# Queries and keys of two attentions projected with (dimension, head) on the rows and moved to the heads' rows by transfers, not by TensorE transposes

## What was changed

Attention A: one matmul each for queries and keys with the weights as the stationary operand gives rows (dimension, head) and columns tokens. DVE adds the bias and splits both into three bf16 tiles (`thirds`), and twelve transfers lay those into the six parts of `qTa` and `kTa`. A_split and A_turn go; the values are projected in a step of their own, A_v.

Attention B: for each group of four heads two matmuls give the two halves of the rope part, each with 32 dimensions x 4 heads on the rows and 256 tokens on the columns. DVE multiplies both halves by (cos, -sin) and by (sin, cos) tables, POOL adds the products, and two transfers per group bring the halves to the heads' rows of `qT` and `kwT`. The part without rope has steps of its own (B_qn, B_wn), which ACT copies out as it does B_kn. B_qT and B_wT go. The host gives the weights in the order that this needs. The list ORDER is new. The mean over tokens in the gate moves from the matrix `mean_of` into the scale of the exponential.

```diff
+    B_krope B_q:0 B_rank B_qn:0 B_v:0 B_v:1 B_vw:0 A_norm B_krT B_out A_xT B_kn:0 F1_norm A_qk F1_xT F1_h:0
+    B_max1:0 B_qn:1 B_kn:1 B_pos B_max1:1 B_max1:2 B_q:1 A_max:0 B_vw:1 A_max:1 B_q:2 A_max:2 B_w:0 A_max:3
+    B_max1:3 B_keep F1_h:1 A_max:4 F1_h:2 B_sel A_max:5 A_max:6 A_v A_max:7 A_max:8 B_q:3 B_wn:0 A_max:9
+    A_max:10 A_max:11 B_max1:4 B_wn:1 A_m B_max1:5 F1_out B_max1:6 A_t:0 A_t:1 B_gate B_max1:7 A_t:2 B_max1:8
+    A_t:3 B_max1:9 A_t:4 B_max1:10 A_t:5 B_max1:11 B_w:1 A_t:6 B_m1 A_pv:0 B_max3:0 A_t:7 B_max3:1 A_t:8 B_ks
+    A_t:9 B_max3:2 B_w:2 B_t1:0 B_t1:1 B_ksT B_soft B_t1:2 A_t:10 B_max3:3 B_vs A_t:11 B_max3:4 B_t1:3 A_pv:1
+    B_pv1:0 B_max3:5 B_t1:4 B_max3:6 B_t1:5 B_w:3 A_o B_t1:6 B_pv1:1 B_t1:7 A_yT B_s2T:0 A_out B_max3:7 F0_norm
+    B_t1:8 B_s2T:1 B_pv1:2 B_t1:9 F0_xT B_max3:8 B_max3:9 F0_h:0 B_t1:10 B_max3:10 B_max3:11 F0_h:1 F0_h:2
+    B_t1:11 B_m3 B_s2:0 B_s2:1 B_pv1:3 B_n2:0 F0_out B_t3:0 B_t3:1 B_t3:2 B_t3:3 B_t3:4 B_n2:1 B_t3:5 B_t3:6
+    B_norm B_pv3:0 B_pv3:1 B_t3:7 B_t3:8 B_xT B_p2:0 B_pv3:2 B_t3:9 B_small B_t3:10 B_p2:1 B_t3:11 B_rms B_pv2:0
+    B_pv3:3 B_nT B_imp B_pv2:1
...
-RING = 4
+RING = 3
...
+        STACKED = [((0, 1, 2), (0, 3, 5)), ((3, 4), (1, 4)), ((5,), (2,))]
...
+                def heads_in(name, g, dst, sem):
+
+                    sp.wait_ge(*at(i, "roped", done("roped", name, g)))
+                    for half in range(2):
+                        sp.dma_start(dst[NOPE * half:NOPE * (half + 1), G * g:G * g + G, :],
+                                     full[:, ring_of(name, g), half, 0, :]).then_inc(s[f"{sem}{g}"], 16)
+
+                def stack(_):
+
+                    for third, (q_parts, k_parts) in enumerate(STACKED):
+                        sp.wait_ge(*at(i, "split", third + 1))
+                        for stacks, of, parts in ((qTa, 0, q_parts), (kTa, 1, k_parts)):
+                            for part in parts:
+                                sp.dma_start(stacks[DA * part:DA * (part + 1), :, :], thirds[:, third, of, :])\
+                                    .then_inc(s["stacked"], 16)
+
+                part_of = dict(A_out=a_out, F1_out=f1_out, A_qk=stack, B_q=lambda g: heads_in("B_q", g, qT, "q_in"),
+                               B_w=lambda g: heads_in("B_w", g, kwT, "w_in"),
...
-                def project_heads(name, n, g, lhsT, w, rows, needs=None):
+                def project_group(name, g, w, xT, needs):
+
+                    b = fill(name, g, needs)
+                    for part in range(2):
+                        mm = pe.matmul(b[:, part * T:(part + 1) * T], w[:, g, part, :], xT, start=True, stop=True)
+                    filled(mm)
+
+                def project_nope(name, n, w, xT, needs):
+
                     b = fill(name, n, needs)
-                    filled(pe.matmul(b[0:rows, 0:G * DB], lhsT, w[:, G * g:G * g + G, :], start=True, stop=True))
-
-                def turn_heads(name, n, src):
-
-                    for j in range(G):
-                        mm = pe.transpose(bank_of(name, n)[0:DB, j * P:(j + 1) * P], src(j), ident[:, :])
-                    filled(mm)
-
-                def turn_roped(name, n, source):
-                    fill(name, n)
-                    pe.wait_ge(*at(i, "roped", done("roped", source, n)))
-                    turn_heads(name, n, lambda j: full[:, ring_of(source, n), j, :])
+                    for g in range(2 * n, 2 * n + 2):
+                        mm = pe.matmul(b[:, g % 2 * T:(g % 2 + 1) * T], w[:, g, 2, :], xT, start=True, stop=True)
+                    filled(mm)
...
-                def a_qkv(tb):
-                    b = fill("A_qkv", tb, needs=emptied("A_xT"))
-                    filled(pe.matmul(b[:, 0:3 * C], xnT[:, tb * P:(tb + 1) * P], wqkv[:, :], start=True, stop=True))
-
-                def a_turn(n):
-
-                    tb, is_k, half = n // 4, n // 2 % 2, n % 2
-                    b = fill("A_turn", n)[0:2 * KA, :].bitcast(BF16)
-                    pe.wait_ge(*at(i, "k_split" if is_k else "q_split", tb + 1))
-                    carry_waits()
-                    stack = kstack if is_k else qstack
-                    for j in range(H // 2):
-                        wide = 2 if j < H // 2 - 1 else 1
-                        mm = pe.transpose(b[0:wide * KA, j * P:(j + 1) * P],
-                                          stack[:, tb, half * 8 + j:half * 8 + j + wide, :, :]
-                                          .rearrange("p w s d -> p (w s d)"), ident_h[:, :])
+                def a_qk(_):
+
+                    b = fill("A_qk", needs=emptied("A_xT"))
+                    for of in range(2):
+                        mm = pe.matmul(b[:, of * T:(of + 1) * T], wqkv[:, of * C:(of + 1) * C], xnT[:, :], start=True, stop=True)
+                    filled(mm)
+
+                def a_v(_):
+                    b = fill("A_v", needs=emptied("A_xT"))
+                    for tb in range(TB):
+                        mm = pe.matmul(b[:, tb * C:(tb + 1) * C], xnT[:, tb * P:(tb + 1) * P], wqkv[:, 2 * C:3 * C],
+                                       start=True, stop=True)
                     filled(mm)
 
                 def a_max(g):
                     if g == 0:
-                        taken("A_turn", 7)
+                        pe.wait_ge(*at(i, "stacked", 32 * PARTS))
                     max_scores("A_max", g, USES["A"])
...
+                def b_q(g):
+                    project_group("B_q", g, wq, nT[0:QL, :], emptied_before("B_nT") if g == 0 else None)
+
+                def b_qn(n):
+                    project_nope("B_qn", n, wq, nT[0:QL, :], emptied_before("B_nT") if n == 0 else None)
 
...
+                def b_w(g):
+                    project_group("B_w", g, wwink, xnT_b[:, :], emptied_before("B_xT") if g == 0 else None)
+
+                def b_wn(n):
+                    project_nope("B_wn", n, wwink, xnT_b[:, :], emptied_before("B_xT") if n == 0 else None)
 
...
+                    for g in (2 * u, 2 * u + 1):
+                        pe.wait_ge(*at(i, f"q_in{g}", 32))
+                    taken("B_qn", u)
...
                 def b_max3(m):
                     if m % PIECES == 0:
-                        taken("B_wT", 2 * (m // PIECES) + 1)
+                        g = m // PIECES
+                        pe.wait_ge(*at(i, f"w_in{g}", 32))
+                        taken("B_wn", g // 2)
...
                         pe.wait_ge(*at(i, f"k_spread{g}", 16))
-                        taken(*max([("B_qT", 2 * g + 1), ("B_kn", g // 2)], key=ORDER.index))
+                        pe.wait_ge(*at(i, f"q_in{g}", 32))
+                        taken(*max([("B_qn", g // 2), ("B_kn", g // 2)], key=ORDER.index))
...
-                def heads_out(name, n, dst):
-                    g, tb = n // 2, n % 2
-                    empty(name, n, dst[0:DB, G * g:G * g + G, tb * P:(tb + 1) * P],
-                          lambda b: b[0:DB, :].rearrange("p (j t) -> p j t", t=P))
-
...
-                def a_turn(n):
-                    tb, is_k, half = n // 4, n // 2 % 2, n % 2
-                    empty("A_turn", n, (kTa if is_k else qTa)[0:KA, half * 8:half * 8 + 8, tb * P:(tb + 1) * P],
-                          lambda b: b[0:KA, :].bitcast(BF16).rearrange("p (j t) -> p j t", t=P))
-
...
+                def nope_out(name, n, dst):
+
+                    act.wait_ge(*at(i, *was_filled(name, n)))
                     for j in range(G):
-                        ins = act.activation(k1T[ROPE:DB, 2 * G * n + j:2 * G * (n + 1):G, :],
-                                             bank_of("B_kn", n)[NOPE * j:NOPE * (j + 1), :]
+                        ins = act.activation(dst[ROPE:DB, 2 * G * n + j:2 * G * (n + 1):G, :],
...
-                def rope_ring(name, n):
-                    before_it = RING_STEPS.index((name, n)) - RING
+                def turn_group(name, g):
+                    before_it = RING_STEPS.index((name, g)) - RING
                     if before_it >= 0:
-
-                        source, m = RING_STEPS[before_it]
-                        dve.wait_ge(*at(i, *was_filled(source + "T", m)))
-                    rope(name, n, full[:, ring_of(name, n), :, :], cosx[:, n % 2, :], sinx[:, n % 2, :])
+                        other, m = RING_STEPS[before_it]
+                        dve.wait_ge(*at(i, f"{'q' if other == 'B_q' else 'w'}_in{m}", 32))
+                    b = full_bank(name, g)[:, :].rearrange("p (k t) -> p k t", k=2)
+                    products = full[:, ring_of(name, g), :, :, :]
+                    dve.tensor_tensor(products[:, 0, :, :], b, turns[:, 1:3, :], ALU.mult)
+                    empties(dve.tensor_tensor(products[:, 1, :, :], b, turns[:, 0:2, :], ALU.mult))
...
-                def a_qkv(tb):
-                    b = full_bank("A_qkv", tb)
-                    v_of = va[:, tb, 0:VA * H].rearrange("p (h d) -> p h d", h=H)[:, :, VA // 2:VA // 2 + DA]
```

(142 more changed lines are left out.)

71 lines of the change are left out of this document (23 added, 48 removed).

## The computation

```python
x = x + attn_a(layernorm(x))   # 16 heads of 8, causal
x = x + ffn(layernorm(x))
x = x + attn_b(layernorm(x))   # 16 heads of 96 (32 nope + 64 rope), three attentions
x = x + ffn(layernorm(x))

# attention B
nq = rms(x @ w_cq) * g_qnorm                      # 96 wide
q  = concat(nq @ w_dq_nope, rope(nq @ w_dq_rope)) # per head 32 + 64
ckv = rms(x @ w_ckv) * g_kvnorm
k1 = concat(ckv @ w_dk_nope, rope(x @ w_krope) / 16)
a1 = attn(q, k1, ckv @ w_dv, causal)
a2 = attn(q, ks, vs)           # keys and values of the 32 tokens with the top scores
kw = concat(nope, rope) of x @ w_wink
a3 = attn(q, kw, x @ w_winv, causal)
out = (g0 * a1 + g1 * a2 + g2 * a3) @ w_proj

def rope(x, cos, sin):
    x1, x2 = split(x, 2)
    return concat(x1 * cos - x2 * sin, x1 * sin + x2 * cos)
```

## Where the time went without the edit

| | |
|---|---|
| time before, median of 3 runs | 3939.57 us (3938.28 to 3942.3) |
| profiled execution | 3939.4 us, span 3937.6 us |
| granted PE clock, mean | 0.992 |
| PE busy | 3718.3 us (94%) |
| DVE busy | 2990.3 us (76%) |
| ACT busy | 1816.0 us (46%) |
| POOL busy | 697.3 us (18%) |
| DMA queue of SyncE | 70640 packets, 48.11 MB, 6.0% of 16 engines |
| chain of waits, by engine | PE 85%, DVE 7%, ACT 4%, issue 3% |

### One profiled run, no edit

The page is one execution under the profiler, slowest core; times in us unless marked ns, Lnnn a source line. Parts: engine busy times, 40 slices in busy tenths (PEclk is TensorE's granted clock), DMA queues, the critical chain, the costliest instruction groups (busy, mean ns, idle before and its releaser), DMA issues.

```text
span 3937.6 us, 80986 instructions
## 1 busy us (share of the span) xinstructions
PE 3718.3 (94%) x32567; PEld 2672.5 (68%) x32887; DVE 2990.3 (76%) x6833; ACT 1816.0 (46%) x3244; POOL 697.3 (18%) x1288
## 2 busy tenths in 40 slices
PE   2799999999999999999999999999999999999998
PEld 1477766677666677666677766677666777666776
DVE  3577777877777777778777778777778777778776
ACT  1344444444444444444444444444444444444443
POOL 0111121111121111221111221111221111221111
PEclk9899999999999999999999999999999999999999
DMA  2000000000000000000000000000000000000000
GB/s 53 13 14 4 15 15 13 14 15 4 15 15 14 14 15 4 15 15 14 14 15 4 15 14 15 13 15 5 15 13 15 14 15 4 15 13 15 13 14 4
DMA packets 71007, 53.28 MB, mean 14 GB/s; under 512 B 17200, under 2 KB 70192, under 8 KB 70640
## 3 DMA queue, kind: packets, MB, share of 16 engines
q1 hardware_dynamic: 70640, 48.11, 6.0%
HBM read 9.29 MB, written 4.19 MB: 3 GB/s over the span
## 4 chain that ended last, share of the span: by engine, by line
PE 85%; DVE 7%; ACT 4%; issue 3%; POOL 1%; DMA 1%; SPq 1%; DVEq 0%; POOLq 0%; ACTq 0%
PE sk L556 20%; PE by_dve L573 9%; PE by_dve L606 9%; PE sq L540 7%; PE sq L543 5%; PE by_act L611 5%; PE by_act L646 4%; PE sk L559 4%; PE by_dve L622 2%; PE by_act L590 2%; PE by_dve L629 2%; PE by_dve L623 2%; ACT k1T L950 2%; PE by_act L771 2%; PE by_act L697 1%
## 5 line engine op out<-in xcount | busy, mean ns | idle before, releaser
L916 ACT ACTIVATE probs<-sk 128x512 f32<-128x512 f32 x1152 | 683.7, 596 | 830.7 <-PE sk L559 697.8
L1384 POOL TENSOR_TENSOR full<-full,swapped 128x256 f32<-128x256 f32 x512 | 373.1, 729 | 1719.9 <-DVE swapped L1159 1715.6
L1081 DVE TENSOR_REDUCE negs_b<-sq 128x2 f32<-128x512 f32 (+1 forms) x768 | 518.9, 686 | 128.5 <-PE sq L543 113.0
L1110 DVE RECIPROCAL rb<-by_dve 128x256 f32<-128x256 f32 x256 | 449.4, 1756 | 99.3 <-PE by_dve L573 96.6
L1156 DVE TENSOR_TENSOR full<-by_dve,cosx 128x384 f32<-128x384 f32 x512 | 284.2, 555 | 214.1 <-PE by_dve L606 89.4
L556 PE MATMUL sk<-qT,k1T 128*128 128x128 f32 (+1 forms) x2048 | 402.9, 330 | 0.0
L556 PE MATMUL sk<-qT,kwT 128*128 128x128 f32 (+1 forms) x2048 | 396.7, 331 | 1.6 <-DMA qT<-shift_b 1.6
L1362 POOL TENSOR_TENSOR rstd<-var,minus_half 128x2 f32<-128x2 f32 (+1 forms) x161 | 123.0, 764 | 1367.7 <-DVE var L1069 907.4
L543 PE MATMUL sq<-mask_q,ident_h 128*128 128x256 bf16 (+1 forms) x1152 | 360.8, 313 | 0.0
L559 PE MATMUL sk<-mask_k,ident_h 128*128 128x256 bf16 (+1 forms) x1152 | 356.7, 310 | 0.0
L556 PEld LDWEIGHTS sk<-qT,k1T 128*128 128x128 f32 x2048 | 311.2, 191 | 49.9 <-issue 19.5
(11 more groups left out here) (225 smaller groups left out, 6705.0 us busy)
## 6 DMA issues: line engine op xcount, KB each, us to landing
k1T<-shift_b SPq DMA_DIRECT2D x128, 256.0 KB, 4.7
x<-L_attn_a_x SPq DMA_DIRECT2D x32, 128.0 KB, 2.1
out<-y SPq DMA_DIRECT2D x32, 128.0 KB, 1.8
qT<-shift_b SPq DMA_DIRECT2D x64, 16.0 KB, 2.1
wselk<-L_attn_b_w_selk SPq DMA_DIRECT2D x1, 512.0 KB, 5.4
wwink<-L_attn_b_w_wink SPq DMA_DIRECT2D x1, 512.0 KB, 6.3
wlora<-L_attn_b_w_dq_rope SPq DMA_DIRECT2D x1, 384.0 KB, 4.6
before<-c_before SPq DMA_DIRECT2D x1, 256.0 KB, 2.4
```

The source lines that it names most:

```text
L916: act.activation(probs[:, slot_of_probs(use["t"], g), t, :], sk[n % 2][:, :], ACT.Exp, scale=use["scale"]).then_inc(s["probs"], 1)
L1081: dve.tensor_reduce(dst[:, int(m % PIECES > 0), first + hs[0]:first + hs[-1] + 1], sq[n % 2][:, :].rearrange("p (j w) -> p j w", w=w), AX_ ...
L1110: then(dve.reciprocal(rd, b[:, T:2 * T]))
L1384: pool.tensor_tensor(dst, dst, swapped[:, begun("roped", (name, n)) % 2, :, :], ALU.add)\
```

## Measured

The edit cost 3.2% of the run time.

The changed kernel takes 4065.79 us (median of 4 runs, 4059.84 to 4070.83) against 3939.1 us before: a ratio of 1.0319, 95% interval 1.0301 to 1.0338. It is 127 us slower, where 349 us faster was forecast. The profiled execution spans 4069.0 us at a mean granted clock of 0.935; the one before spans 3937.6 us at 0.992.

The account below looks back on a forecast made before the run. The prediction took PE, busy 94% of the span, to bound the kernel: 3940 us less 390 us of removed transposes gives 3550, plus 40 us for new waits gives 3590 us, range 3530 to 3690.

Parts of the forecast that it names:

- PE bounds the kernel, and its work shrinks by 390 us: PE, busy 94% of the span, sets the time; removed transposes save 12.2 us a sequence, 390 us over 32 sequences.
- The two sizes: PE time held per removed transpose group: about 0.45 us for four f32, about 0.62 us for eight bf16.
- DVE: Operation pairs over 512 columns at 0.70 us each, 358 us in all; DVE falls to about 2800 us, behind PE.
- The wait: New transfers stay off PE's path if the order leaves room (256 KB lands in 4.7 us); new waits add 40 us.
- The other transfers: B's share of the 28 new transfers per sequence, 64 or 128 KB each, forecast off PE's path if the order leaves room.
- The strongest other way: Serial DVE, POOL, queue and landing idle PE 1.6 us at nine score starts: 460 us, about 4010 us; chance of slower 0.04.
- the 40 us: Allowance added for new PE waits at the heads' first scores and where DVE, at nearly 80%, empties banks late.

## Looking back

### Why the prediction was wrong

**The cause of the outcome.** The kernel became 127 us slower because attention A's queries and keys now reach the heads' rows by twelve transfers of 64 KB per sequence, and these land long after PE has run out of other work. PE stands still for 9.7 us on average in each of 32 sequences (310 us of its 638 us of idle time), and goes on at 1.2 GHz. With these transfers left out from the second sequence on, and their wait with them, the kernel took 3749.7 us in place of 4065.8, 190 us less than before the change; with PE kept busy by extra matmuls in the wait, which does not shorten the wait itself, it took 3972.3 us, so about 94 us of the loss are clock.

**PE bounds the kernel, and its work shrinks by 390 us: right.** The forecast took 16 groups of four f32 transposes at 0.45 us and 8 groups of eight bf16 transposes at 0.62 us, 12.2 us a sequence, from 3718 us of busy time, which leaves 3328. The run with PE kept busy was at a clock of 0.991 and had 3627.5 us of busy time; less its 1,408 extra matmuls, about 310 us, that is about 3320 us. So PE's work shrank by about 398 us. The two sizes were the durations of the weight loads; the matmul rows of the same groups last longer (0.60 and 0.76 us) and overlap their neighbours, and the 398 us are the net of all that changed on PE, so the price of one group is not shown by itself. The page shows 3431 us only because part of the work runs at half the clock.

**DVE: right in the changed operations.** 0.70 us for each operation on 512 columns was forecast; they took 0.69 and 0.68 us, 351 us in all against 497 before. DVE's total is 2875 us and not 2800, so this size was missed by 75 us, but DVE doesn't set the pace: 71% of the span.

**The wait: this step failed.** The forecast put the transfers off PE's path "if the order leaves room", measured them by a landing of 4.7 us for 256 KB, and priced all new waits at 40 us net on 219 us of idle time. Idle time became 638 us. The mistake lies in pricing one transfer and not the queue. In one sequence of the changed kernel the first of the twelve is issued at 1395.8 us of the trace and the last lands by 1411.7, 16 us for 768 KB. Two terms were left out:

- The issues. The queue takes 0.61 to 0.67 us for each and 7.9 us for the twelve, while DVE has split all values 1.9 us after the first of them is issued.
- The shape. With 8 destination rows per transfer and runs of 512 bytes the engines move about 60 GB/s, with 64 rows and runs of 1 KB 177 GB/s, so the last transfer lands 8 us after its issue; two of B's transfers come right behind and share the engines in that time. With 16 rows by 8 heads in place of 8 by 16, all else equal, it landed after 2.5 us, the wait fell to 5.0 us, and the kernel took 3885.2 us. That is 181 us less than the changed kernel by the shape alone. A packet took 28 ns on average there and 86 ns with 8 rows; why it is three times as long is not shown.

From the start of the projection (1392.9) it is 8.5 us until PE has run out of what the new order puts ahead of A's scores, at 1401.4, and the last transfer lands 18.8 us after that start; the difference is this sequence's wait of 10.3 us. The forecast did not set the one against the other, though the order was in the diff.

**The other transfers: as forecast.** B's sixteen transfers of 128 KB a sequence land in 3.0 us (the median), and PE waited for them 0.9 us in all. They cost something only behind A's: when PE was freed from waiting for A's stacks, with eight of the twelve still in the queue, it waited 97 us for B's queries, and 2.7 us when the stacks were left out.

**The clock: missing from the forecast.** It was 0.992 before and I left it there. After a pause of 10.3 us it was at 1.2 GHz for some 12 us of gapless work. At full clock the work would be about 3320 us and it took 3431, some 110 us; the run that kept PE busy got 94 us back.

**The strongest other way: right in direction, wrong in shape.** It had nine starts of scores wait 1.6 us each, 14.4 us a sequence. It was one start that waited 9.7 us, and the clock behind it.

**What remains.** The excess over the forecast is 4066 - 3590 = 476 us. Leaving out A's transfers recovers 316 of them. The other 160 us stay in that run: 132 us of idle time (394 against 262 forecast) and 27 us of busy time (3355 against 3328). Its trace names the new order's short waits, of 0.7 to 1.9 us a sequence: for ACT's copy of B's queries (52 us), for DVE's sum (40), for the normed tokens of F1 and their copy (26 and 29), for those of A (71, of which 35 are the start), and for DVE's maxima (60, against 15 before). Whether another order could hide these was not tried. Even without A's transfers the time lies above the range of 3530 to 3690 us, so the 40 us were too little for the order alone.

### What to carry to other kernels

When on-chip transfers replace work of the engine that bounds a kernel, write the whole chain down: the last producer, the number of issues times the issue time of the queue, what is in the queue ahead, and the rate for this very shape; and compare the sum (18.8 us here, from the start of the projection) with the work that the order leaves from the same point (8.5 us). A landing time taken from a transfer with 64 destination rows says nothing of one with 8: going from 8 to 16 rows at the same bytes was worth 181 us here. A wait of PE can cost more than its length, so price the work behind it at the low clock too: 94 us here on top of 310.

### What the runs showed of the hardware

- The pause of 10.3 us took PE's clock from 2.4 to 1.2 GHz, and it came back only after about 12 us of busy PE: a pair of matmuls of 512 columns took 1.02 us ahead of the pause and 1.91 us behind it. 44 matmuls with no use in each pause kept the clock at 0.991 of full speed and made the kernel 94 us faster. The Trainium skill (TensorE: Matmul & The Clock Gate, section Part 1: The HAM clock gate) has the low clock as the default state that activity lifts. The trace agrees, with 0.50 in the pause and 1.00 in the stretch from 1424 us, behind those 12 us of work.
- A shorter wait does not bring the clock back by itself: with A's scores moved later PE's wait for the transfers fell from 310 to 87 us in all, the mean clock fell from 0.935 to 0.924, and PE was busy 102 us longer at the same work. The time still fell, by 52 us.
- Twelve transfers of 128 runs of 512 bytes landed 8 us after the last issue with 8 destination rows each, and 2.5 us after it with 16. The profile counts 8 packets under 512 bytes for each transfer of 8 rows and 16 for each of 16 rows, and a packet took 86 and 28 ns on average.
- Transfers that nobody waits for still cost: eight stacks a sequence set aside in unused rows delayed the next transfers of the same queue by 3.0 us of PE's waiting, 97 us in all.
